# Block sums on TensorE in groups of 32 instead of 16

**Profile.** How to read it: one execution, slowest core, us unless ns; L and a number is a source line. 1 busy time by engine, 2 the same in 40 slices (tenths; PEclk the granted TensorE clock), 3 DMA queues, 4 the chain that set the end, 5 groups by cost and what they waited for, 6 DMA issues and landing times.

```text
span 1714.2 us, 16897 instructions
## 1 busy us (share of the span) xinstructions
PE 1459.8 (85%) x7024; PEld 490.7 (29%) x7024; DVE 932.0 (54%) x843; ACT 84.3 (5%) x137; POOL 604.6 (35%) x646
## 2 busy tenths in 40 slices
PE   3117878989967999998986899998998699999999
PEld 1002223323322333322322233333333233333333
DVE  0003646766744455675744455666764444677771
ACT  0000000000000000000000000000000000000001
POOL 7774443331265433223155533331235533000000
PEclk9557889999978999999997899999998899999999
DMA  4111211211111112111111211221111201011100
GB/s 155 26 27 39 59 42 39 60 55 53 56 46 42 40 35 60 56 49 45 53 42 42 65 36 35 58 60 30 55 60 43 64 22 52 23 47 47 47 2 0
DMA packets 29619, 79.96 MB, mean 47 GB/s; under 512 B 11684, under 2 KB 11684, under 8 KB 29416
## 3 DMA queue, kind: packets, MB, share of 16 engines
q1 hardware_dynamic: 8928, 57.75, 9.9%
q0 software_dynamic: 20480, 21.01, 6.1%
q10 hardware_dynamic: 136, 0.14, 0.0%
HBM read 78.84 MB, written 0.01 MB: 46 GB/s over the span
## 4 chain that ended last, share of the span: by engine, by line
PE 79%; another core or an unknown queue 10%; issue 7%; DVE 3%; DMA 1%; POOL 0%; ACT 0%; DVEq 0%
PE t_ps L324 48%; PE z_ps L340 20%; PE tr_ps L346 5%; DVE prod L284 3%; PE tr_ps L306 3%; PE tr_ps L350 1%; PE t_ps L346 1%; PE t_ps L350 0%; POOL rows L202 0%; DMA rows<-tbl,idx_all 0%; PE tr_ps L353 0%; DVE prod L287 0%; DMA idx_all<-idx 0%; PE t_ps L353 0%
## 5 line engine op out<-in xcount | busy, mean ns | idle before, releaser
L284 DVE TENSOR_TENSOR prod<-t_ps,e_t 128x1024 f32<-128x1024 f32 x760 | 887.5, 1218 | 705.3 <-PE t_ps L324 432.1
L324 PE MATMUL t_ps<-e_t,w 64*128 64x512 f32 x3200 | 905.3, 651 | 210.4 <-issue 141.9
L202 POOL DMA_INDIRECT rows<-tbl,idx_all x640 | 603.9, 944 | 842.4 <-PE tr_ps L306 643.5
L324 PEld LDWEIGHTS t_ps<-e_t,w 64*128 64x128 f32 x3200 | 306.8, 196 | 745.9 <-issue 460.5
L340 PE MATMUL z_ps<-prod,strip 128*32 128x512 f32 x3200 | 374.4, 600 | 9.3 <-issue 9.3
L340 PEld LDWEIGHTS z_ps<-prod,strip 128*32 128x32 f32 x3200 | 95.0, 110 | 275.8 <-issue 256.1
L346 PE MATMUL tr_ps<-z_t,w 128*128 128x512 f32 x182 | 97.7, 649 | 3.3 <-issue 2.8
L215 ACT ACTIVATE e_t<-tr_ps 128x512 f32<-128x512 f32 x80 | 47.8, 597 | 951.9 <-PE tr_ps L306 733.9
L306 PE MATMUL tr_ps<-ident,rows 128*128 128x128 f32 x320 | 57.8, 308 | 29.3 <-DMA rows<-tbl,idx_all 29.3
L287 DVE TENSOR_TENSOR prod<-t_ps,e_t 128x512 f32<-128x512 f32 x80 | 54.6, 683 | 38.7 <-PE t_ps L324 29.0
L306 PEld LDWEIGHTS tr_ps<-ident,rows 128*128 128x128 f32 x320 | 36.9, 152 | 97.9 <-issue 83.2
(11 more groups left out here) (17 smaller groups left out, 11.0 us busy)
## 6 DMA issues: line engine op xcount, KB each, us to landing
w<-weights SPq DMA_DIRECT2D x56, 960.0 KB
rows<-tbl,idx_all POOLq DMA_INDIRECT x640
w<-w1z SPq DMA_DIRECT2D x1, 1792.0 KB
w<-w2p SPq DMA_DIRECT2D x1, 512.0 KB
idx_all<-idx SPq DMA_DIRECT2D x1, 320.0 KB, 3.1
z_t<-dense_t ACTq DMA_DIRECT2D x8, 16.0 KB
y_out_dram<-h ACTq DMA_DIRECT2D x4, 2.0 KB
b<-b1c SPq DMA_DIRECT2D x1, 2.0 KB
```

Source lines behind the costliest of these rows:

```text
L202: nc.gpsimd.indirect_dma_start(out=rows[:, slot, t, E * f:E * f + E], out_offset=None, in_=tables[m * 2 + f], in_offset=bass.IndirectOffse ...
L284: nc.vector.tensor_tensor(dst, src[:, :, :], e_t[:, k, :].unsqueeze(1).broadcast_to([P, 2, NB]), ALU.mult).then_inc(t_free, 1)
L324: last = nc.tensor.matmul(t_ps[unit % T_SLOTS][:, jj, :], w[field, slot, o:o + P], e_t[field, m, :], start=True, stop=True)
```

**Timings so far.**

- time, median of 3 runs: 1715.58 us (1710.61 to 1717.62)
- profiled execution: 1716.34 us, span 1714.2 us
- TensorE busy: 1459.8 us, 85% (3200 records of L324 for 1600 matmuls, 3200 of L340 for 1600)
- VectorE busy: 932.0 us, 54%
- ScalarE, GpSimd busy: 84.3 us, 604.6 us
- mean granted TensorE clock: 0.918 of full speed
- chain that ended last: TensorE 79%, of it L324 48%, L340 20%

**Reference program.**

```python
e = jnp.stack([tbl_f[ids[:, f]] for f in range(40)], axis=1)     # 2048 x 40 x 64
p, q = e[:, rowidx], e[:, colidx]                                # 780 pairs i < j
z = jnp.einsum('bie,fie,bif->bi', p, param, q)                   # 2048 x 780
h = jnp.concatenate([z, dense_ctx], axis=1)
h = jnp.maximum(h @ W_top1 + b_top1, 0.0)                        # 796 -> 512
h = jnp.maximum(h @ W_top2 + b_top2, 0.0)                        # 512 -> 256
y = h @ W_top3
```

**Modification.** A group of sums now holds 32 blocks (about 17 units), so a chunk has twelve such groups and a thirteenth of 16 blocks. The products of a group must stay until it is summed, so `prod` has 21 slots. To make room, the pairs' matrices come in pieces of 10 units instead of 15, still three slots deep. A z tile is two groups of 64 blocks; the last holds the 16-block group alone, and the dense inputs move into free rows of it, so the wait for them moves to the end of the first layer. The number of matmuls, of products and of z tiles (seven) stays.

```diff
-PIECE = 15
+PIECE = 10
-PROD_SLOTS = 12
+PROD_SLOTS = 21
 LAG = 3
-SUMS = 16
+SUMS = 32
 COLS = 4
-GROUPS = NBLK // SUMS
-Z_FIRST = [0, 4, 8, 12, 16, 20, 23, 25]
+GROUPS = -(-NBLK // SUMS)
+Z_FIRST = [0, 2, 4, 6, 8, 10, 12, 13]
-DENSE_TILE = 5
+DENSE_TILE = 6
...
 def group_at(group):
     c, g = divmod(group, GROUPS)
-    return c * NU + BLOCKS[SUMS * g + SUMS - 1][0] + LAG
+    return c * NU + BLOCKS[min(SUMS * g + SUMS, NBLK) - 1][0] + LAG
...
                 pe.wait_ge(t_free, group_at(group) - LAG + 1)
-                for b in range(SUMS * g, SUMS * g + SUMS):
+                for b in range(SUMS * g, min(SUMS * g + SUMS, NBLK)):
                     u, jj, _ = BLOCKS[b]
                     v = b - Z_FIRST[t] * SUMS
                     col, r = v % COLS, v // COLS
                     last = nc.tensor.matmul(z_ps[32 * col:32 * col + 32, :], strip[:, 30 - 2 * r:62 - 2 * r],
                                             prod[:, (c * NU + u) % PROD_SLOTS, jj, :], start=r == 0,
-                                            stop=b + COLS >= Z_FIRST[t + 1] * SUMS)
+                                            stop=b + COLS >= min(Z_FIRST[t + 1] * SUMS, NBLK))
                 last.then_inc(summed, 1)
...
             pe.wait_ge(z_copied, c * ZT + ZT - 1)
-            pe.wait_ge(dense_in, (c + 1) * 32)
             for t in range(ZT - 1):
                 layer1(c, 0, t, banks[0])
...
             pe.wait_ge(z_copied, (c + 1) * ZT)
+            pe.wait_ge(dense_in, (c + 1) * 32)
             for s in range(KH1):
                 layer1(c, s, ZT - 1, banks[s]).then_inc(step_ps, 1)
```

**Outcome.** Run time went up by 0.68%.

The change made the kernel a little slower: 1727.07 us (1717.68 to 1730.5), against 1715.11 us (1710.61 to 1717.62) for the kernel before in the same comparison, a ratio of 1.0068 with a 95% interval of 1.0051 to 1.0085. The prediction said 1728 us.

The account below looks back on a forecast made before the run. Two limits were said to alternate: VectorE paces units behind the tower's stretch, TensorE limits elsewhere, beside the tower above all. 1715.6 + 22 - 7, rounded down a little because transposes already cut some cover, gave 1728 us, range 1710 to 1742.

Parts of the forecast that it names:

- That VectorE's pace is what makes a long sum dear: Behind the tower's stretch: VectorE paces units at 1.14 us against TensorE's 0.85; each sum costs it 2.47 us of idling.
- The price of a merged pair, 0.9 us: Behind the tower's stretch: 2.27 us of cover lost, less 1.17 restart and 0.2 change of form, about 0.9 us more.
- The number of pairs that pay it, 25: Some 26 of 48 pairs behind the tower's stretch, 3 more in the first chunk, counted as 25 for lower clock.
- The cost term: Merged pairs behind the tower's stretch and in the first chunk, counted as 25, add 22 us.
- The saving in the other pairs, 7 us: In the other 23 pairs, beside the tower above all, TensorE limits; each saves 0.2 to 0.4 us, -7 us.
- The rival way: TensorE limits nearly everywhere, only changes of form count: 48 x 0.37 = 18 us less, 1698 us; chance of faster 0.12.
- The dense inputs, slots and weight pieces: Dense load hides behind 15 us of first-layer matmuls at the end; smaller weight pieces still asked for 20 units ahead.

**Why the prediction was right, and where its terms were off.**

**Main cause.** Behind the tower's matmuls VectorE sets the pace: 1.14 us for a product (9.14 us for eight) against 0.85 us of TensorE for its unit. TensorE's block sums interrupt the supply, and the three t_ps slots let VectorE work on for only 2.27 us, however long the sum. These 2.27 us are the sum's cover. A sum of 32 blocks lasts 7.0 us instead of 3.57 for 16, so VectorE idles 5.90 us, against twice 2.47 us. That is 0.96 us more per merged pair in the cleanest place, 0.87 us on average in the last chunk behind the tower's matmuls. With the gathers of chunks 2 to 4 left out of both kernels, where all stretches can be compared, 9 stretches of two merged pairs give +1.75 us apiece, 15.8 us together; everything else sums to -1.7 us, and the profiled execution with groups of 32 was 14.1 us longer. With the gathers the measured price was 12 us (1715.11 to 1727.07).

**That VectorE's pace is what makes a long sum dear: right.** With products of half the width, VectorE carries no queue into a sum, and 64 blocks of the last chunk took 0.68 us less with groups of 32 than with groups of 16, where full products took 1.75 us more. The whole kernels went the same way, 1623.54 us against 1651.67, but most of those 28.1 us lie in stretches with gathers, so their size measures something else as well. Groups of 8, whose sum of 1.85 us is shorter than the cover, cut the idle time of a sum to 0.87 us and brought the kernel to 1642.55 us, where the kernel before took 1699.93 us beside it.

**The price of a merged pair, 0.9 us: right.** It was cover lost (2.27 us), less one restart (1.17 us) and one change of matmul form (0.2 us; the sums' own lengths give 2 x 3.57 - 7.01 = 0.13 us). 0.87 to 0.96 us were measured.

**The number of pairs that pay it, 25: too many.** I took every unit behind the tower's stretch, and three more pairs of the first chunk, less a few for a lower clock. Without gathers only 18 pairs pay it in full. A turn between chunks (from the fifth copy of a z tile to the first of the next chunk) holds four merged pairs and costs 0.19 us in all: its first two pairs cost 0.62 us together, and the two in the next chunk give 0.43 us back. A likely reason is that transposes for the next chunk, and its first rows, which are short and need one each, make TensorE the limit there; no run separates that. The cost term measured 15.8 us, not 22.

**The saving in the other pairs, 7 us: too large too.** Without gathers a merged pair beside the tower saved 0.21 us (0.42 us per 64 blocks), the lower end of my 0.2 to 0.4, on only six pairs; all 30 remaining pairs saved 1.7 us together. The two errors nearly cancel: 22 - 7 = 15 us was forecast, 14.1 us found without gathers. That the total of 1728 us met the measured 1727.07 us so closely is luck: it needed this cancelling, a rounding down by 2.6 us, and gathers that changed the difference little. The rival way, 0.37 us saved on each of the 48 pairs, took its 0.37 from no row; only halved products came near it, with 0.34 us a pair in the last chunk. The Trainium skill, page TensorEngine Tiling (Array Packing), section "Tiling Modes", Key Properties, says that a change of tiling mode drains the engine. The trace agrees that a change of form costs: 0.21 us behind a unit (1.06 us less 0.85), and 0.34 us for both changes around a sum, by which two merged pairs with halved products shortened 64 blocks by 0.68 us.

**The dense inputs, slots and weight pieces: right that they cost nothing.** With the 21 product slots and weight pieces of 10 units alone, groups still of 16, the ratio to the kernel before was 0.9965 (0.9924 to 1.0006). The wait for the dense rows was not tried alone, but it has 15 us of first-layer matmuls ahead of it: from the last sum's start to the end the kernel takes 33.6 us in both profiled executions (1680.62 to 1714.2, 1693.05 to 1726.6).

**What the prediction left out: the gathers.** It named no stall beside them, yet the kernel before without those of chunks 2 to 4 took 1538.72 us, 174 us less than with them. In the chunks that have them the change's price can't be read off single stretches. From the fourth to the fifth copy of a z tile chunks 1 to 3 even became 3.2, 3.8 and 0.8 us shorter, the turns 4.7, 2.4 and 7.8 us longer, and the first chunk up to its third copy 7.0 us shorter, while turns of kernels with the same grouping differed by up to 7 us between executions. Their part in the net price is the difference between 14.9 us without them (1553.64 against 1538.72) and 12.0 us with them, which the intervals hardly separate. How each stall meets the sums stays open.

**What to carry to other kernels.**

When one engine alternates between feeding a slower one and work of its own, the length of each block of own work should stay under what the buffered slots cover: here three slots give 2.27 us, so the kernel with sums of 1.85 us beat that with sums of 3.57, and that one beat the kernel with sums of 7.0. Coarser grouping saves changes of form (0.34 us a pair at most here) only where the feeding engine is itself the limit. More slots for the results of the slow engine did not help (21 instead of 12: a ratio of 0.9965, with 1 inside its interval), since the cover lies in the slots ahead of it.

**What the runs showed of the hardware.**

Gathers cost far more than the waits for their rows suggest. TensorE's waits for gathered rows come to 29.3 us in the kernel before and to 28.8 us without the gathers of chunks 2 to 4, yet without them the kernel took 1538.72 us against 1712.54. The mean granted TensorE clock of its profiled execution was 0.970 instead of 0.918, so part of the 174 us is time at a lower clock. The three turns between chunks show both parts: before, each took 164 to 167 us at a granted clock of 0.87 to 0.88, with TensorE busy for 138 to 139 us and idle for 26 to 30; without the gathers each took 120 us at 1.00, with TensorE busy for nearly all of it. One stall beside gathers in the kernel before, GpSimd first, then ScalarE, then VectorE, then TensorE:

```profile
779.05 0.94 POOL L202 DMA_INDIRECT rows<-tbl,idx_all  x1 [0.30 <-issue]
780.30 0.95 POOL L202 DMA_INDIRECT rows<-tbl,idx_all  x1 [0.30 <-issue]
```

```profile
780.21 0.60 ACT L220 ACTIVATE z_t<-z_ps 128x512 f32<-128x512 f32 x1 [8.28 <-remote]
```

```profile
771.08 3.68 DVE L284 TENSOR_TENSOR prod<-t_ps,e_t 128x1024 f32<-128x1024 f32 x3
783.07 4.63 DVE L284 TENSOR_TENSOR prod<-t_ps,e_t 128x1024 f32<-128x1024 f32 x4 [8.32 <-remote]
```

```profile
773.14 3.64 PE L340 MATMUL z_ps<-prod,strip 128*32 128x512 f32 x32
776.71 2.85 PE L324 MATMUL t_ps<-e_t,w 64*128 64x512 f32 x12
784.35 6.01 PE L324 MATMUL t_ps<-e_t,w 64*128 64x512 f32 x16 [4.79 <-DVE prod L284]
```

The sum and three units are over by about 779.6 us. In a quiet stretch VectorE starts 1.17 us after the first of the units, which would be 777.9; here it starts at 783.07, 1.8 us after the burst of eight gathers ends, and TensorE stands for 4.79 us. The copy of z_ps, too, comes 3.4 us late. Products that run back to back when a burst starts do run on beside it: here the burst starts at 771.57 us, and the three products from 771.08 us take 3.68 us as elsewhere. With groups of 8, where VectorE rests only 0.87 us per sum, the stretches of 64 blocks behind the tower lost 2.1 to 2.8 us against the same stretches of the last chunk, where the kernel before lost 4.3 to 7.5. But with halved products and groups of 16, where VectorE rests at every unit, they lost 4.4 to 6.1 us, no more than before. Whether it is the rest that lets the gathers in is open.

The Trainium skill, page SBUF — State Buffer, section "SBUF: two separate sides", tells of a port pair shared by VectorE and GpSimd and held as an exclusive lock, by VectorE's two-port modes or by two SBUF inputs beside a GpSimd instruction that reads SBUF. The product here has one input in PSUM and one in SBUF, so that rule alone would leave it free; leaving the gathers out shows that the lost time hangs on them, but not through which resource, and ScalarE's late copy speaks against this port pair as the whole of it.
